# Combine and projection matmuls in strips of 32 output rows, each in its own slot

**Profile.** The page is one execution under the profiler, slowest core; times in us unless marked ns, Lnnn a source line. Parts: engine busy times, 40 slices in busy tenths (PEclk is TensorE's granted clock), DMA queues, the critical chain, the costliest instruction groups (busy, mean ns, idle before and its releaser), DMA issues.

```text
span 4233.4 us, 92654 instructions
## 1 busy us (share of the span) xinstructions
PE 4021.8 (95%) x38148; PEld 1374.1 (32%) x38148; DVE 3231.6 (76%) x7789; ACT 3875.6 (92%) x4129; POOL 1785.5 (42%) x2058
## 2 busy tenths in 40 slices
PE   3899999999999999999999999999999999999984
PEld 1233333333333333333333333333333333333322
DVE  7467778778778777878777778777878777777755
ACT  0999999999999999999999999999999999999990
POOL 1125453345454335444334444334444344444324
PEclk7999999999999999999999999999999999999997
DMA  2101111101111111111111111110111110111100
GB/s 69 42 23 42 51 51 36 51 31 36 51 51 36 51 32 36 51 51 42 45 34 38 46 51 44 43 40 32 46 51 47 40 46 26 46 51 46 31 16 11
DMA packets 82279, 176.08 MB, mean 42 GB/s; under 512 B 6288, under 2 KB 7640, under 8 KB 81856
## 3 DMA queue, kind: packets, MB, share of 16 engines
q1 hardware_dynamic: 79568, 169.24, 12.3%
q10 hardware_dynamic: 2288, 0.92, 0.1%
HBM read 86.18 MB, written 83.89 MB: 40 GB/s over the span
## 4 chain that ended last, share of the span: by engine, by line
PE 78%; ACT 18%; DVE 2%; POOL 1%; issue 0%; DMA 0%; SPq 0%; POOLq 0%; DVEq 0%
PE sums_acc L475 37%; ACT probs L643 18%; PE scores L455 13%; PE bank L510 8%; PE bank L486 8%; PE bank L558 6%; PE bank L524 2%; PE bank L536 2%; PE bank L530 1%; PE bank L565 0%; PE scores L510 0%; POOL hidden L695 0%; DMA probs<-in_expert_b 0%; POOL rstd L670 0%; POOL hidden L696 0%
## 5 line engine op out<-in xcount | busy, mean ns | idle before, releaser
L643 ACT ACTIVATE probs<-scores 128x1024 f32<-128x1024 f32 x4096 | 3873.9, 1040 | 247.5 <-PE scores L455 229.2
L475 PE MATMUL sums_acc<-probs,values 128*32 128x512 f32 x16384 | 2097.6, 602 | 0.8 <-DVE sums L1019 0.5
L455 PE MATMUL scores<-queries,keys 32*128 32x512 f16 x8192 | 808.1, 385 | 87.1 <-ACT probs L643 84.5
L695 POOL TENSOR_TENSOR hidden<-hidden 128x512 f32<-128x512 f32 x256 | 350.3, 1368 | 884.6 <-DVE x L1090 695.4
L475 PEld LDWEIGHTS sums_acc<-probs,values 128*32 128x32 f32 x16384 | 365.9, 108 | 623.4 <-issue 546.5
L455 PEld LDWEIGHTS scores<-queries,keys 32*128 32x128 f16 x8192 | 205.6, 91 | 1057.5 <-ACT probs L643 759.0
L668 POOL TENSOR_TENSOR variance<-token_stats,eps 128x4 f32<-128x4 f32 x256 | 90.1, 352 | 1022.8 <-DVE token_stats L866 1022.8
L1093 DVE TENSOR_TENSOR hidden<-bank,gates_unscaled 128x512 f32<-128x512 f32 x499 | 343.5, 688 | 196.6 <-PE bank L486 193.7
L510 PE MATMUL bank<-padded,w_conv 128*128 128x512 f16 x1674 | 415.9, 388 | 17.5 <-DVE padded L857 17.5
L486 PE MATMUL bank<-w_expert,normed 128*32 128x512 f16 x5988 | 416.0, 380 | 3.5 <-DVE hidden L1093 3.5
L486 PEld LDWEIGHTS bank<-w_expert,normed 128*32 128x32 f16 x5988 | 169.4, 96 | 364.1 <-DVE hidden L1093 170.7
(11 more groups left out here) (209 smaller groups left out, 3971.3 us busy)
## 6 DMA issues: line engine op xcount, KB each, us to landing
key_rows<-turned SPq DMA_DIRECT2D x128, 256.0 KB
query_rows<-turned SPq DMA_DIRECT2D x128, 256.0 KB
keys<-key_rows SPq DMA_DIRECT2D x128, 256.0 KB
queries<-query_rows SPq DMA_DIRECT2D x128, 256.0 KB
image<-in_x SPq DMA_DIRECT2D x32, 512.0 KB, 3.6
out_image<-image_out SPq DMA_DIRECT2D x32, 512.0 KB, 3.0
sums<-in_conv_w SPq DMA_DIRECT2D x1, 576.0 KB, 5.3
probs<-in_expert_w SPq DMA_DIRECT2D x1, 512.0 KB, 7.7
```

The source lines that it names most:

```text
L455: last = nc.tensor.matmul(scores[pair % 3][:, head % 2 * HALF:(head % 2 + 1) * HALF], keys[rows, quad, 128 * blk:128 * (blk + 1)], queries ...
L475: last = nc.tensor.matmul(sums_acc[STRIP * head:STRIP * (head + 1), :], values[:, blk, 8 * (quad // 2) + 2 * head + quad % 2, :], probs[:, ...
L643: nc.scalar.activation(probs[:, at % RING, :], scores[at % 3][:, :], ACT.Exp, scale=SCORE_SCALE).then_inc(probs_ready, 1)
L695: link(nc.gpsimd.tensor_tensor(pair[:, 0, :], pair[:, 0, :], pair[:, 1, :], ALU.add))
```

**Starting point.**

| | before |
|---|---|
| median of 3 runs | 4234.37 us (4234.37 to 4234.63) |
| profiled execution | 4235.3 us, span 4233.4 us |
| PE busy | 4021.8 us, 95% |
| ACT busy | 3875.6 us, 92% |
| DVE busy | 3231.6 us, 76% |
| granted TensorE clock, mean | 0.987 of full |

**Task.**

```python
# x: (32 images, 128 channels, 32, 32)
x = x + conv3x3(group_norm(x), conv_weight) + conv_bias
t = to_tokens(x)                                  # (32, 1024 tokens, 128)
# attention layer on ln(t): 16 heads of 8
q = qz_ring(heads(u) + rx_theta)                  # u = ln(t)
ctx = softmax(q @ q.T / sqrt(8)) @ q
x1 = ln(u + ctx @ w_comb.T + b_comb) * g1 + beta1            # "combine"
h = relu((cos(x1[..., :8]) * cos(ry)) @ w1.T + b1)           # "hidden", 512 wide
t = t + ln(x1 + h @ w2.T + b2) * g2 + beta2                  # "project"
# mixture of 8 experts, top 2, on ln(t): "expert", weighted by the gates
t = t + moe(ln(t))
```

**Change tried.** Combine and project now go through `in_strips`: each 128x128 weight tile becomes four of 128x32, each writing 32 output rows, with the same 128 moving columns. Their slots leave `TOGETHER`, which keeps only slots of the convolution. The two parts of the second combining move from groups 50 and 51 to 51 and 52, and an expert job moves from 52 to 50.

```diff
     jobs += [(at, "finish", "expert", n // 2, n % 2)
-             for n, at in enumerate((43, 44, 47, 48, 52, 53, 54, 55, 56, 57, 58, 59, 61, 62, 63))]
-    jobs += [(50 + n, "attend", "combine", 0, n) for n in range(2)]
+             for n, at in enumerate((43, 44, 47, 48, 50, 53, 54, 55, 56, 57, 58, 59, 61, 62, 63))]
+    jobs += [(51 + n, "attend", "combine", 0, n) for n in range(2)]
...
-TOGETHER = (1, 4, 6, 8, 10, 17, 19, 25, 27, 29, 32, 34, 50)
+TOGETHER = (4, 6, 8, 10, 29, 32, 34)
...
                     for n in range(2 * j, 2 * j + 2):
-                        last = nc.tensor.matmul(to[:, 128 * n:128 * (n + 1)],
-                                                context_t[:, 128 * (4 * i + n):128 * (4 * i + n + 1)],
-                                                w_combine[:], start=True, stop=True)
+                        last = in_strips(to[:, 128 * n:128 * (n + 1)], 128,
+                                         context_t[:, 128 * (4 * i + n):128 * (4 * i + n + 1)], w_combine[:], True, True)
...
                         n, chunk = m // CHUNKS, m % CHUNKS
-                        last = nc.tensor.matmul(to[:, 128 * n:128 * (n + 1)], hidden[:, chunk, 128 * n:128 * (n + 1)],
-                                                w_project[:, chunk, :],
-                                                start=(chunk == 0), stop=(chunk == CHUNKS - 1))
+                        last = in_strips(to[:, 128 * n:128 * (n + 1)], 128, hidden[:, chunk, 128 * n:128 * (n + 1)],
+                                         w_project[:, chunk, :], chunk == 0, chunk == CHUNKS - 1)
```

**Effect.** About level: a run takes 0.41% less time than it did.

The changed kernel takes 4216.85 us (median of 6 runs, 4216.36 to 4218.27) against 4234.31 us (median of 6) of the kernel before: ratio 0.9959, 95% interval 0.9949 to 0.997, or 17.5 us less.

What follows compares the result with a forecast made beforehand. ScalarE was taken to set the pace in light slots, TensorE in heavy ones such as projection. Eight projection slots at 2.18 us against 2.245 give 0.5 us an image, 17 us over 32 images: 4218 us, range 4196 to 4280.

Steps and rivals of the forecast that it cites:

- Projection: TensorE's projection slot: in strips 0.88 + 0.98 + 0.32 = 2.18 us against 2.245, 17 us over 32 images.
- Combining: Combine slot: needs 1.74 us of TensorE, under ScalarE's pace, so gives nothing or a microsecond in all.
- a swap of two equal slots: Moving an expert job to slot 50: claimed to exchange two equal slots; no time was put on it.
- The fear that strips of 128 columns come too fast: Projection slot: at 35 ns a strip, 2.42 us, 0.18 more, kernel about 4280 us; slower by over 0.2% had chance 0.25.
- wait longer for VectorE to empty their PSUM bank: First projection part: VectorE has to empty the bank about 1 us earlier, which should just fit.

**Why the prediction was right in its time, and where its sum was wrong.**

The time of 4218 us that was forecast and the 4216.85 us measured are close, but by luck: two terms of the sum were off in opposite directions.

The main cause is the projection in strips. Its matmuls stream as many columns as before, four strips at a time (they start in fours, 0.11 us apart), and the fixed cost of a job is lower. With the combinings as before and only projection in strips and single slots the kernel took 4223.1 us against 4234.3, 11.2 us less of the 17.5. With only the combinings changed it took 4.7 us less.

**Projection: right in its mechanism, a little too large in size.** The prediction built a projection slot of TensorE as 0.88 us of sums, 0.98 for the part and 0.32 for the scores, 2.18 against 2.245, and 17 us in all. Measured were 0.88, 0.99 and 0.33, 2.195 a slot, so 0.05 us for each of eight slots, 0.39 an image, 12.5 us by the traces, of which 11.2 show in the time of the kernel with this part alone. Each term was right to 0.01 us, but the gain is a small difference of large terms: 0.015 us too little in a slot is a quarter of it.

**What brings it is the strips, not the single slots.** A slot can run by itself, or in a pair with its neighbour, where both sums come first and both jobs behind them. For two projection slots the traces show:

| us for two slots | in a pair | in single slots |
|---|---|---|
| 128x128 weights | 4.49 | 4.82 |
| strips of 32 | 4.39 | 4.39 |

With strips alone, in the pairs of before, the kernel took 4222.5 us; with single slots alone 4288.3 us. The cost by column is the same: 16 matmuls of 128x128 take 1.99 us and 8 take 1.09, 0.11 each; 64 strip matmuls take 1.89 and 32 take 0.99, 0.028 each, four of which are 0.11. What differs is the constant of a job, 0.19 us (1.09 less 8 x 0.1125) against 0.09 (0.99 less 32 x 0.028). Two single slots pay the constant twice, a pair once. With strips the sums make up for it: two at 0.88 us ahead of a job of their own shape, against 1.86 for both ahead of scores. With 128x128 weights they take 1.00 each, and nothing makes up for it. The Trainium skill (TensorEngine Tiling (Array Packing), Key Properties) says that a change of tiling mode drains TensorE; the 0.12 us by which the sums are longer ahead of another shape agrees. A load of 128x128 f32 weights takes 192 ns here and one of 128x32 takes 110. The transposes lie between: their 128x128 f32 loads take 141 ns, and four of them 0.59 us to the next scores, a constant of 0.14 at the same cost by column. That the load is the 0.10 us is likely, but was only argued.

**Combining: the step that failed.** The prediction said that a combine slot needs only 1.74 us of TensorE (1.76 measured), is therefore held at ScalarE's pace of 1.84 (two exponentials a slot), and gives nothing or a microsecond in all. It went at 1.76: two slots took 3.52 us instead of 3.69, at both combinings. ScalarE's pace binds only once its backlog has used up the score buffers. Two slots that are 0.08 us too short, behind expert slots of 1.97 us in which it had time to spare, don't get there: its exponentials start 0.91 us apart through both, with no gap, and no scores matmul waits for it. The pair of before was held by ScalarE, but by the pair's own order: three sets of scores 2.18 and 1.51 us apart let ScalarE run dry for 0.24 us and then made TensorE wait (1.19 us from the job's start to the scores, where a job of the same eight matmuls takes 1.09). So here the gain needs both, strips and single slots: with strips in pairs the two slots stay at 3.69 us, and with 128x128 weights in single slots they take 3.93. Two such gains are 0.33 us an image, 10.6 us.

**What was not foreseen: half of that is given back in slot 3,** the one behind the first combining, in which TensorE transposes the finished image. The transposes need GpSimd's sum of the last expert block. Counted from the start of the first combine slot it ended after 4.67 us in both kernels (1995.71 in the changed one, the row below in the one before), whatever TensorE saved, so the first combining's 0.17 us turned into 0.16 us of waiting. In the kernel before TensorE already waited there: the transposes came 0.14 us behind this row, 1.12 us after the sums' start, where 1.00 is possible.

```profile
2004.10 0.46 POOL L698 TENSOR_TENSOR x<-x,hidden 128x128 f32<-128x128 f32 x1
```

The chain of the changed kernel, without the pauses of 0.07 us between additions:

```profile
1991.71 1.78 POOL hidden L693
...
1993.56 1.07 POOL hidden L694
...
1994.70 0.47 POOL hidden L695
...
1995.24 0.47 POOL x L696
1995.71 0.14 issue
1995.85 0.63 PE bank L524 x4
```

With GpSimd's first addition of that block left out (so a part of the expert output is missing, and this is a measurement and no remedy), the kernel took 4207.7 us, 9.2 us less than the changed one, and slot 3 went from 2.17 us to 1.91. Of these 0.26 us, 0.16 are what the change gave back and 0.10 were lost before it too. The sum of the change is 0.39 + 0.33 - 0.16 = 0.56 us an image: the projection gain that was set too high, and the combine gain that was missed, less what slot 3 took, met near the forecast.

**The later second combining: its worth was missed.** The change moves it from slots 50 and 51 to 51 and 52, and an expert job from 52 to 50. The prediction called this a swap of two equal slots. So it is while the combining runs in a pair, whose job comes behind the sums of slot 51 anyway. In single slots its first part would come a slot earlier, before VectorE has its input, the attention's context, transposed: with the combining in slots 50 and 51, all else as changed, the kernel took 4232.9 us, and TensorE waited 0.48 us an image. The 16.1 us that this costs would have undone nearly all of the gain.

**The fear that strips of 128 columns come too fast** (one weight load and matmul in 27 ns; at 35 ns the kernel would be slower) was unfounded: they come every 28 ns. The projection matmuls, the first of which moved forward, don't wait longer for VectorE to empty their PSUM bank either: 1.6 us in the whole kernel, as before.

**What to carry to other kernels.**

Where TensorE alternates between tile shapes, count what each job pays beyond its columns, and give a job the shape of its neighbour; only then does splitting it into single slots cost nothing, and the more even feeding of the next engine comes as a gain. An engine's mean pace is no floor for one or two short slots as long as a buffer stands between. When a stretch of the critical engine gets shorter, look at each wait behind it that ended only just in time: here half of one gain turned into a wait for GpSimd, and one job had to move a slot to keep another.

**What was not expected of the hardware.**

Four column strips with only 128 moving f32 columns each keep the rate of 128x128 weights, 0.11 us for 128 columns of all 128 output rows: with strips in pairs 64 weight loads and 64 matmuls took 1.89 us. The mean granted clock was 0.987 in the changed kernel, as before, and 0.986 in the one with pairs.

GpSimd's addition of 128x512 f32 (`L693`) takes 1.26 us at best and 1.29 at the median, but 1.77 in this place, and the next one 1.06 instead of 0.74. VectorE was at work on the image beside it:

```profile
1991.55 0.80 DVE L850 TENSOR_SCALAR layer<-image,group_stats,group_rstd 128x1024 f32<-128x1024 f32 x1
1992.38 1.66 DVE L853 TENSOR_SCALAR padded<-layer 128x1024 f16<-128x1024 f32 x1
```

The first of these ends 0.64 us after the addition starts, and the addition is 0.49 us longer; the second ends 0.48 us after the next addition starts, and that one is 0.32 us longer. The Trainium skill (SBUF — State Buffer, Who interferes with whom) says that a VectorE instruction in a two-port mode, which `tensor_scalar` can enter, and GpSimd share a pair of ports, and that whichever comes first keeps them for its whole instruction while the other waits. The direction and about the size agree.

Two more readings fit it. With GpSimd's first addition left out, the next one comes beside the same VectorE instruction and is now the long one, 1.22 us instead of 0.74:

```profile
1986.03 0.80 DVE L851 TENSOR_SCALAR layer<-image,group_stats,group_rstd 128x1024 f32<-128x1024 f32 x1
...
1986.19 1.22 POOL L695 TENSOR_TENSOR hidden<-hidden 128x256 f32<-128x256 f32 x1 [0.55 <-DVE hidden L1092]
```

And VectorE waits as well. In the changed kernel a `tensor_scalar` of 128x128 (`L872`) takes 0.34 us where GpSimd is idle. At another place in that trace two take 1.56: the first 0.34, the second, begun 0.09 us after a GpSimd addition, 1.30, and it ends 0.08 us behind that addition.

```profile
2107.45 1.56 DVE L872 TENSOR_SCALAR normed<-attended,token_stats,rstd 128x128 f32<-128x128 f32 x2
...
2107.62 1.31 POOL L693 TENSOR_TENSOR hidden<-hidden 128x512 f32<-128x512 f32 x1
```

No run took VectorE's work away from ahead of slot 3, so that these 0.8 us are what makes it wait stays an argument.
